# Gate logits from 512-column products, the last two experts' outputs by tiles, and a new order of the ends, in an attention and mixture-of-experts kernel

## What was changed

The gates are made with the 4 gate columns, high and low side by side, as weights and 512 activation columns moving. The 8x512 sums are copied to SBUF by ScalarE, transposed by TensorE in four parts, and the high and low halves added by VectorE. The last expert's inner values lie in `pT_hi` and `pT_lo`. The last two experts' output tiles 2 and 3 are made and mixed one by one, in the order (2,2), (3,2), (2,3), (3,3), expert first. `expert_out` is now one call per half, and the order of all lists in `ends` is new (TensorE's, cut, is shown; those of ScalarE, VectorE, GpSimd and the DMA queue are reordered in the same manner).

```diff
+END_MID = 2 * EXPERTS + EXPERTS - 1
+END_TILES = [(e, t) for t in (2, 3) for e in (EXPERTS - 2, EXPERTS - 1)]
+        gate_w = sb("gate_w", [P, KD, 2 * EXPERTS], F32R)
+        gate_st = work[0:2 * EXPERTS, 2, :]
-        last_tile = ps_t[:, 0, 0:D]
+        def end_bank(e, t):
+            if t == 3:
+                return ps_t[:, e % 2, 0:D]
+            return ps_s[:, 2 * (e % 2) + 1, 0:D]
+        def mid_place(b, u):
+            return END_MID if (b, u) == LAST_EXPERT else u
         def mid_part(n, u, i):
+            if u == END_MID:
+                return (pT_hi, pT_lo)[n][:, i, :]
...
+            def gate_products(b, c):
+                out = take_bank("sums", b, c)
+                await_hT(4 + b, c)
+                if b == 0 and c == 0:
+                    pe.wait_ge(gate_w_lo, 1)
+                for k in range(KD):
+                    high, low = hT(b, k, slice(c * CH, (c + 1) * CH))
+                    pe.matmul(out[0:2 * EXPERTS, :], gate_w[:, k, :], high, start=(k == 0), stop=False)
+                    last = pe.matmul(out[0:2 * EXPERTS, :], gate_w[:, k, :], low, start=False, stop=(k == KD - 1))
+                last.then_inc(gate_sums.sem, gate_sums.up(b, c))
             def gate_logits(b, c):
                 out = take_bank("gate", b, c)
-                pe.wait_ge(ln_f.sem, ln_f.at(4 + b, c, KD - 1))
-                if b == 0 and c == 0:
-                    pe.wait_ge(moe_ld, 32)
+                pe.wait_ge(gate_out.sem, gate_out.at(b, c))
                 for t in range(TC):
-                    for k in range(KD):
-                        last = pe.matmul(out[:, t * EXPERTS:(t + 1) * EXPERTS], hf[:, k, t * P:(t + 1) * P],
-                                         w_gate[:, k, :], start=(k == 0), stop=(k == KD - 1))
+                    last = pe.transpose(out[:, 2 * t * EXPERTS:2 * (t + 1) * EXPERTS], gate_st[:, t * P:(t + 1) * P],
+                                        ident[0:2 * EXPERTS, 0:2 * EXPERTS])
                 last.then_inc(gate_mm.sem, gate_mm.up(b, c))
...
+            def end_tile(e, t):
+                u = EXPERTS * (NC - 1) + e
+                if (1, u) == LAST_EXPERT:
+                    pe.wait_ge(last_lo[1], 1)
+                else:
+                    pe.wait_ge(mid_lo_done.sem, mid_lo_done.at(1, 2 * u + 1))
+                if t == 2:
+                    pe.wait_ge(mixed.sem, mixed.at(1, 2 * u - 3))
+                else:
+                    pe.wait_ge(t_lo.sem, t_lo.at(LAST, NT - 1, 1))
+                out_tile(mid_place(1, u), end_bank(e, t), t).then_inc(tile_mm.sem, tile_mm.up(e, t))
...
             def ends():        # TensorE, from the last unit on
+                scores(LAST, 4)
+                gate_products(0, 0)
                 transposes(LAST, 2)
-                transposes(LAST, 3)
-                scores(LAST, 4)
                 out_project(LAST - 1, 1, 0)
                 scores(LAST, 5)
+                transposes(LAST, 3)
+                gate_logits(0, 0)
...
-                expert_out(1, 5)
-                expert_out(1, 6)
-                expert_out(1, 7)
+                expert_out(1, 5, 0)
+                expert_out(1, 5, 1)
+                expert_out(1, 6, 0)
+                expert_out(1, 7, 0)
+                end_tile(2, 2)
+                end_tile(3, 2)
+                end_tile(2, 3)
+                end_tile(3, 3)
...
+            def high_gates():      # ScalarE
+                act.wait_ge(moe_ld, 32)
+                act.activation(gate_w[:, :, 0:EXPERTS], w_gate[:, :, :], ACT.Copy).then_inc(gate_w_hi, 1)
+            def gate_rows(b, c):
+                act.wait_ge(gate_sums.sem, gate_sums.at(b, c))
+                if b or c:
+                    act.wait_ge(gate_mm.sem, gate_mm.at(b, 0) if c else gate_mm.at(b - 1, 1))
+                else:
+                    act.wait_ge(rope_done.sem, rope_done.at(LAST, 3))
+                act.activation(gate_st[:, :], m_bank("sums", b, c)[0:2 * EXPERTS, :],
+                               ACT.Copy).then_inc(gate_out.sem, gate_out.up(b, c))
             def high_mid(b, n):
                 u = n // 2
                 act.wait_ge(gelu_done.sem, gelu_done.at(b, n))
-                if 8 * b + u >= 2:
+                if (b, u) == LAST_EXPERT:
+                    act.wait_ge(pv_mm.sem, pv_mm.at(LAST, 1))
+                elif 8 * b + u >= 2:
                     act.wait_ge(out_mm.sem, 16 * b + 2 * (u - 1))
...
             def gate_copy(b, c):       # VectorE
                 dve.wait_ge(gate_mm.sem, gate_mm.at(b, c))
-                dve.tensor_copy(logit[:, tiles_of(c), :], m_bank("gate", b, c)[:, 0:TC * EXPERTS].rearrange(
-                    "p (t e) -> p t e", e=EXPERTS)).then_inc(gate_got.sem, gate_got.up(b, c))
+                both = m_bank("gate", b, c)[:, 0:2 * TC * EXPERTS]
+                dve.tensor_reduce(logit[:, tiles_of(c), :], both.rearrange("p (t h e) -> p t e h", h=2, e=EXPERTS), AX.X,
+                                  ALU.add).then_inc(gate_got.sem, gate_got.up(b, c))
...
                 mix(1, 6, 0)
-                mix(1, 6, 1)
                 mix(1, 7, 0)
-                mix_tile(2)
+                mix_tile(2, 2)
                 tail_stats(0)
-                mix_tile(3)
+                mix_tile(3, 2)
+                mix_tile(2, 3)
+                tail_shift()
+                mix_tile(3, 3)
                 tail_stats(1)
-                tail_shift()
                 tail_stats(2)
                 tail_rows(1)
                 tail_rows(2)
...
+            def low_gates():       # GpSimd
+                pool.wait_ge(gate_w_hi, 1)
+                pool.tensor_tensor(gate_w[:, :, EXPERTS:2 * EXPERTS], w_gate[:, :, :],
+                                   gate_w[:, :, 0:EXPERTS].bitcast(F32), ALU.subtract).then_inc(gate_w_lo, 1)
```

More of the change, by code:

```diff
@@ L303, in build @@
         we_lo = event("we_lo", we_pieces)
+        gate_w_hi = sem("gate_w_hi")
+        gate_w_lo = sem("gate_w_lo")
+        gate_sums = event("gate_sums", chunks)
+        gate_out = event("gate_out", chunks)
         gate_mm = event("gate_mm", chunks)
@@ L313, in build @@
         mid_lo_done = event("mid_lo_done", mids)
-        out_mm = event("out_mm", mids)
-        mixed = event("mixed", mids)
+        pairs = [(b, n) for b, n in mids if (b, n) not in ((1, 13), (1, 15))]
+        out_mm = event("out_mm", pairs)
+        mixed = event("mixed", pairs)
+        tile_mm = event("tile_mm", END_TILES)
+        tile_mixed = event("tile_mixed", END_TILES)
         bias_scaled = event("bias_scaled", [(e,) for e in SCALED])
         bias_added = event("bias_added", [(e,) for e in SCALED])
-        tile_mm = sem("tile_mm")
         last_lo = [sem(f"last_lo{g}") for g in range(2)]
         tail_nmr = sem("tail_nmr")
-        tile_mixed = sem("tile_mixed")
         mix_links = Steps(sem("mix_links"))
@@ L411, in _ @@
         def _(pe):
-            freed = {"gate": gate_got, "pv": o_lo, "pvs": acc_done, "wo": acc_done, "mid": gelu_done}
+            freed = {"gate": gate_got, "sums": gate_out, "pv": o_lo, "pvs": acc_done, "wo": acc_done, "mid": gelu_done}
             def take_bank(*use):
@@ L664, in expert_in, with out_tile @@
                     last.then_inc(mid_mm.sem, mid_mm.up(b, 2 * u + i))
-            def expert_out(b, u):
-                e = u % EXPERTS
+            def out_tile(u, out, t):
+                e, tile = u % EXPERTS, slice(t * P, (t + 1) * P)
+                for i in range(2):
+                    last = product(out, (mid_part(0, u, i)[:, tile], mid_part(1, u, i)[:, tile]),
+                                   (we2_part(0, e, i), we2_part(1, e, i)), i == 0, i == 1)
+                return last
@@ L668, in expert_out @@
+            def expert_out(b, u, g):
+                e, n = u % EXPERTS, 2 * u + g
                 if b == 0 and u < EXPERTS:
                     pe.wait_ge(we_lo.sem, we_lo.at(2, e))
-                if (b, u) != LAST_EXPERT:
+                if (b, u) == LAST_EXPERT:
+                    pe.wait_ge(last_lo[g], 1)
+                else:
                     pe.wait_ge(mid_lo_done.sem, mid_lo_done.at(b, 2 * u + 1))
[L672 to L691, removed]
@@ new lines, in expert_out @@
+                if n >= 4:
+                    pe.wait_ge(mixed.sem, mixed.at(b, n - 4))
+                elif b:
+                    pe.wait_ge(mixed.sem, mixed.at(0, 12 + n))
+                else:
+                    pe.wait_ge(exp_done.sem, exp_done.at(LAST, NT - 1))
+                for t in range(2):
+                    last = out_tile(mid_place(b, u), ps_s[:, n % 4, t * D:(t + 1) * D], 2 * g + t)
+                last.then_inc(out_mm.sem, out_mm.up(b, n))
+            def end_tile(e, t):
[6 more added lines that the diff above has]
+                    pe.wait_ge(mixed.sem, mixed.at(1, 2 * u - 3))
+                else:
+                    pe.wait_ge(t_lo.sem, t_lo.at(LAST, NT - 1, 1))
```

(256 more changed lines are left out.)

171 lines of the change are left out of this document (70 added, 101 removed).

## The program it belongs to

```python
x = h.reshape(-1, d)
raw = jax.nn.softmax(x @ w_gate, axis=-1)          # w_gate: 256 x 4
top_vals, top_idx = jax.lax.top_k(raw, TOP_K)      # 2 of 4
w = jax.nn.softmax(top_vals, axis=-1)
comb = jnp.zeros((t, E), x.dtype).at[jnp.arange(t)[:, None], top_idx].add(w)
hmid = jax.nn.gelu(jnp.einsum('td,edi->tei', x, we1) + be1[None], approximate=False)
eout = jnp.einsum('tei,eid->ted', hmid, we2) + be2[None]
out = jnp.einsum('te,ted->td', comb, eout)
...
x = _layernorm(x + ffn(x), axis=-1)
```

## Where the time went without the edit

| what | us |
|---|---|
| time, median of 3 runs (lowest, highest) | 1120.58 (1119.83, 1121.37) |
| profiled execution: its time | 1120.56 |
| profiled execution: span of its profile | 1118.7 |
| TensorE busy, share of the span | 1108.5, 99% |
| VectorE busy | 830.4, 74% |
| ScalarE busy | 743.3, 66% |
| GpSimd busy | 640.1, 57% |
| share of TensorE in the chain that ended last | 95% |

### Its profile

How to read it: one execution, slowest core, us unless ns; L and a number is a source line. 1 busy time by engine, 2 the same in 40 slices (tenths; PEclk the granted TensorE clock), 3 DMA queues, 4 the chain that set the end, 5 groups by cost and what they waited for, 6 DMA issues and landing times.

```text
span 1118.7 us, 20425 instructions
## 1 busy us (share of the span) xinstructions
PE 1108.5 (99%) x7132; PEld 1012.9 (91%) x7132; DVE 830.4 (74%) x1978; ACT 743.3 (66%) x1577; POOL 640.1 (57%) x515
## 2 busy tenths in 40 slices
PE   9999999999999999999999999999999999999997
PEld 8999899999999999999999999999999999888996
DVE  7776777777777777777777777777777777875677
ACT  5666857666666666666666666666666666767664
POOL 2217666565556555565555555565555555867665
PEclk9999999999999999999999999999999999999999
DMA  4002412121212121212121212121212112221001
GB/s 176 1 1 62 128 39 53 39 62 39 52 40 62 38 53 38 63 38 53 38 62 39 52 39 62 39 51 38 59 37 52 38 44 57 58 85 58 1 20 57
DMA packets 33286, 56.55 MB, mean 51 GB/s; under 512 B 5792, under 2 KB 10016, under 8 KB 33184
## 3 DMA queue, kind: packets, MB, share of 16 engines
q1 hardware_dynamic: 33040, 55.21, 19.4%
q10 hardware_dynamic: 144, 0.03, 0.0%
HBM read 17.47 MB, written 4.19 MB: 19 GB/s over the span
## 4 chain that ended last, share of the span: by engine, by line
PE 95%; DVE 2%; issue 1%; DMA 1%; POOL 0%; ACT 0%; SPq 0%; POOLq 0%; DVEq 0%; ACTq 0%
PE ps_m L440 58%; PE ps_s L440 24%; PE ps_t L590 12%; PE ps_m L487 1%; DVE acc L1741 0%; PE ps_m L648 0%; DMA work<-in_attn_w 0%; DVE ps_s L1701 0%; PE ps_m L461 0%; DVE pT_lo L1708 0%; DVE rows L1636 0%; POOL qk_lo L2283 0%; PE ps_t L440 0%; DMA work<-work 0%; ACT work L1083 0%
## 5 line engine op out<-in xcount | busy, mean ns | idle before, releaser
L2225 POOL TENSOR_TENSOR work<-work,rope 128x512 f32<-128x512 f32 x128 | 166.9, 1304 | 224.4 <-DMA work<-work 224.3
L1708 DVE TENSOR_TENSOR pT_lo<-ps_t,pT_hi 128x512 fp32r<-128x512 f32 (+3 forms) x408 | 210.5, 550 | 27.9 <-ACT pT_hi L1132 25.7
L1132 ACT ACTIVATE pT_hi<-ps_t 128x512 fp32r<-128x512 f32 (+3 forms) x408 | 182.7, 489 | 70.1 <-PE ps_t L590 69.9
L1701 DVE CUSTOM_DVE_ANT_0 ps_s<-ps_s,causal 128x128 f32<-128x128 f32 (+7 forms) x272 | 203.3, 765 | 6.6 <-PE ps_s L440 4.2
L2236 POOL TENSOR_TENSOR qk_lo<-work,qk_hi 128x512 fp32r<-128x512 f32 x128 | 162.9, 1292 | 19.8 <-ACT qk_hi L1089 19.8
L2229 POOL TENSOR_TENSOR work<-work 128x512 f32<-128x512 f32 x128 | 167.8, 1311 | 10.0
L1741 DVE SCALAR_TENSOR_TENSOR acc<-ps_m,rinv,acc 128x256 f32<-128x256 f32 x272 | 118.7, 478 | 65.4 <-PE ps_m L440 64.2
L1083 ACT ACTIVATE work<-ps_m,bqk 128x512 f32<-128x512 f32 x128 | 88.7, 693 | 114.0 <-PE ps_m L440 114.0
L1125 ACT ACTIVATE prob_b<-ps_s,nmax 128x640 f32<-128x640 f32 (+3 forms) x136 | 130.3, 958 | 19.5 <-DVE nmax L1701 16.5
L440 PE MATMUL ps_s<-qk_hi 128*128 128x384 f32 (+5 forms) x384 | 141.1, 367 | 0.0
L1662 DVE SCALAR_TENSOR_TENSOR work<-ps_m,bqk,rope 128x512 f32<-128x512 f32 x128 | 95.4, 746 | 53.0 <-ACT work L1083 52.6
(11 more groups left out here) (215 smaller groups left out, 2819.8 us busy)
## 6 DMA issues: line engine op xcount, KB each, us to landing
work<-work SPq DMA_DIRECT2D x256, 128.0 KB, 2.3
wst<-in_head_qk SPq DMA_DIRECT2D x16, 256.0 KB, 2.9
acc<-in_x_tiles SPq DMA_DIRECT2D x8, 256.0 KB, 6.6
wo_st<-in_L_ffn_wo SPq DMA_DIRECT2D x16, 128.0 KB, 2.3
wst<-in_pair_v SPq DMA_DIRECT2D x8, 256.0 KB, 3.0
x_rows<-acc SPq DMA_DIRECT2D x4, 512.0 KB, 3.6
wst<-in_expert SPq DMA_DIRECT2D x8, 256.0 KB, 2.8
rope<-x_rows SPq DMA_DIRECT2D x4, 512.0 KB, 3.6
```

The costliest lines, as they stand in the source:

```text
L1132: act.activation(pT_hi[:, slots, cols], t_bank(u, i, j)[:, 0:size * P].rearrange("p (j q) -> p j q", q=P), ACT.Copy).then_inc(t_hi.sem, t_ ...
L1701: dve.tensor_tensor_reduce(s, s, causal[:, T - (i + 1) * P:T], -1.0, ABOVE_ALL, ALU.add, ALU.min, accum_out=nmax[:, u % 2, i:i + 1]).then_ ...
L1708: dve.tensor_tensor(pT_lo[:, slots, cols], t_bank(u, i, j)[:, 0:size * P].rearrange("p (j q) -> p j q", q=P), pT_hi[:, slots, cols].bitcas ...
L2225: pool.tensor_tensor(qs[:, x % 2, :], qs[:, x % 2, :], sin_t[:, c * CH:(c + 1) * CH], ALU.mult).then_inc(sin_done.sem, sin_done.up(u, x))
```

## On the chip

Change in run time: -0.29%.

| | before | after |
|---|---|---|
| time, median (lowest, highest), first set | 1121.03 us (1119.62, 1121.37), 7 runs | 1116.71 us (1116.3, 1118.38), 7 runs |
| ratio, first set | | 0.9971, 95% interval 0.9962 to 0.9981 |
| time, median, a later set | 1119.28 us, 20 runs | 1117.55 us, 11 runs |
| ratio, later set | | 0.9982, interval 0.9973 to 0.9991 |
| span of the executions, median, a later set | 1117.5 us, 20 runs | 1115.0 us, 11 runs |

The change is faster: by 4.3 us in the medians of the first set, by 1.7 us in those of the later one. The two intervals meet between 0.9973 and 0.9981, which is 2.1 to 3.0 us. The spans, from the first to the last record, agree better from set to set. The time is 1.8 to 1.9 us longer than the span in the kernel before, in every execution of the later sets, but 1.8 to 2.9 us longer in the changed kernel.

What follows compares the result with a forecast made beforehand. TensorE was taken to bound the stretch touched from 1012.6 us to its last product, with VectorE as the tail. Gates 1.6, order 0.8 and end 0.6 us sum to 3.0 us saved: 1117.6 us, range 1114.8 to 1121.2 us.

Steps and rivals of the forecast that it cites:

- The gates: Gate products on TensorE: 1.36 us or less per chunk instead of 1.68, 1.3 to 2 us saved in all.
- The order of the ends: TensorE between 975 and 990 us: idle time and lowered clock cost some 2.7 us; 0.8 us counted as gained.
- The end: VectorE's tail from the last expert's first mixes: 0.5 us gained, plus 0.1 us by the inner-value buffer, 0.6 us together.
- VectorE's part: Last expert's mix of tiles 0 and 1 starts 1.44 us earlier, two tiles (0.8 us) mixed behind it: 0.5 us gained.
- TensorE's part: At the end, the wait for the buffer of inner values: 0.1 us gained.
- The strongest way to the other side: 975 to 1012 us: longer VectorE or ScalarE waits, lowered clock, cost 4 us: 1122.6 us; slower by over 0.2%: chance 0.13.

## Afterwards

### Why the prediction came out right in the sum, with one term wrong

Forecast was 1117.6 us, 3.0 us less; measured were 1116.71 us, 4.3 us less, and 1.7 us less in a later set of runs. What the runs support is 2 to 3 us: the spans of the executions in the later sets, from the first to the last record, are 2.3 to 2.5 us shorter. The main cause is the gates' time on TensorE, 1.9 us. That the sum came out so near is in part luck: the new order gave nothing of the 0.8 us counted for it, while the gates and the end each gave some 0.3 us more than counted.

**The gates, forecast 1.3 to 2 us, counted as 1.6.** Right, and the main cause. One chunk's gates took 1.68 us of TensorE's chain in 16 passes that each load 128 columns of weights to move 4; now four products and four transposes take 1.27 us, 0.41 us less, four times 1.6 us. With the new order and the old end in both kernels, new gates against old measured 1117.84 against 1119.75 us, 1.9 us; the traces of those two place it as 1.3 us before the second expert's products and 0.7 us behind them. With the new end in both kernels the median times are 1117.55 and 1118.80 us, 1.25 us apart, from two sets of runs, but the median spans are 1115.0 and 1116.9 us, 1.9 us apart, and so it is in the traces. The 0.3 us above the sum are not explained by waits: one for the layer norm's high part fell from 0.6 to 0.2 us, but one of 0.6 us for `acc` came in, and in all TensorE was idle for 1.2 us instead of 1.3 us up to the second expert's products. The transposes were bounded by 0.11 us each and took 0.085. The new work on ScalarE and VectorE thus costs TensorE no more idle time in sum, as forecast; but that is the work of the new order. The new gates in the old order, placed by hand, took 1148.25 us, 29 us more than before, by waits and by the clock falling after them. So the order earns no time of its own, yet the old lists with the new work put into them in this one way did not carry the gates' gain; whether another way would was not tried.

**The order of the ends, forecast 0.8 us of a possible 2.7.** This is the step that failed. With only the new order the kernel took 1119.75 us against 1119.15, ratio 1.0007 (0.9997 to 1.0016): nothing. By the traces it wins 0.7 us before the second expert's products and loses 0.4 us behind them; the latter isn't traced to a line. In the changed kernel the waits between 975 and 990 us are as long as before, 1.2 against 1.1 us; they have only moved. And the 3.4 us at half clock, 1.7 of the 2.7 us, were a feature of one execution: the same kernel profiled again has a granted clock of 1.00 there, and needs 88.2 us for a way that took 89.5. I took a single profile's clock for a property of the kernel. Such a stretch lowers the mean granted clock of an execution by 0.0015. The first profile of the kernel before has 0.997; 30 of its 58 executions in the later sets have 0.999, which hardly leaves room for one, and the other 28 have 0.998. All seven above 1120.4 us are among those with 0.999, so that something else can make this kernel as slow. Whether such stretches are why it took 1121.03 us in the first set and 1119.2 us in the later ones stays open; there are no profiles and no clocks of those other runs.

**The end, forecast 0.6 us.** Right in direction, too small in all. VectorE's part is 0.3 us (4.19 to 3.90 us from the last product to the start of its last instruction), where 0.5 was estimated. The last expert's first mix was to start 1.44 us earlier against TensorE's end; it started 1.2 us earlier (2.6 against 1.4 us ahead), as VectorE was still at the mixes of the expert before. What follows it, with two tiles more to mix, took 0.9 us longer, where 0.8 was counted. TensorE's part, the wait for the inner values in their buffer, is 0.2 us where 0.1 was counted. The term that was left out is the stores: the first of the three last stores is now issued 1.6 us before the start of VectorE's last instruction (1111.2 and 1112.8 us) and no longer in one row with the other two 0.4 us before it (1115.3 and 1115.7 us), and the end of the profile comes 2.6 instead of 3.0 us after that start. These 0.3 and 0.4 us stand in every profile: 4.2 and 3.0 us in the four with the old end, 3.9 and 2.6 us in the three with the new. No run moved the stores alone, so that they make the 0.4 us is read from the traces and not shown by itself. Together it is 0.9 us by the traces, 0.95 us by the medians of the two kernels that differ by the end with the old gates (1119.75 and 1118.80), and 0.3 us by the two with the new gates (1117.84 and 1117.55, from two sets), whose median spans are 1.0 us apart (1116.0 and 1115.0).

**The strongest way to the other side**, longer waits and a lower clock from 975 to 1012 us, did not come with the change. It came in the kernel with the new gates in the old order, and there it cost far more than the 4 us set for it.

**What stays open.** From the third last attention unit to the end the changed kernel is 3.1 to 3.2 us shorter than the second profile of the kernel before, the whole span only 2.3 to 2.5 us by the medians. The rest is lost at the front, in code that the change does not touch, and no run shows why.

### What to carry to other kernels

A product with few moving columns is dear for what it moves (0.105 us a pass for 4 columns here, 0.23 us for 512); turn it round, so that the few columns are the weights, if the copy and the small transpose behind it can be hidden. A low granted clock, or a start-up wait, in one profile is no term for a sum before a second profile of the same kernel shows it again. Where work for the bounding engine is made cheaper by handing pieces to others, look at their lists too: here the one attempt without new lists lost 29 us. Compare spans as well as times where a gain is this small.

### What the runs showed of the hardware

The clock fell to 1.2 GHz for 3.4 us in one of two profiles of one kernel, in which TensorE did the same work with the same waits ahead of it, the longest 0.5 us; the rows do not tell what made the difference. In the kernel that took 1148.25 us TensorE waited for 7.6 and 5.4 us at a stretch, and both times it came back to work at 1.2 GHz (granted clock 0.57 from 1025 to 1033 us and from 1100 to 1108 us). There the clock also fell for 3.4 us in the stretches from 1008 to 1012 us and from 1080 to 1084 us (0.57 in both), each within 1.3 us behind a wait of 2.0 us.

Transposes of 8x128 fp32 parts stand 0.085 us apart (0.34 us for four) where 128x128 ones stand 0.11 us (0.87 us for eight): the small operand saves little.
